# Two edge lists sorted in one pass, part of the scatters beside the experts, and rows of keys broadcast from DRAM

**Trace summary.** The page is one execution under the profiler, slowest core; times in us unless marked ns, Lnnn a source line. Parts: engine busy times, 40 slices in busy tenths (PEclk is TensorE's granted clock), DMA queues, the critical chain, the costliest instruction groups (busy, mean ns, idle before and its releaser), DMA issues. The chain is left out here.

```text
span 5882.4 us, 97841 instructions
## 1 busy us (share of the span) xinstructions
PE 4252.4 (72%) x21872; PEld 3116.7 (53%) x21873; DVE 3721.4 (63%) x12368; ACT 1203.5 (20%) x4133; POOL 3044.6 (52%) x3038
## 2 busy tenths in 40 slices
PE   5999669999952954777747777477764996566194
PEld 2666447777742633555535555355542664455062
DVE  6777548887872334777848778477788774345233
ACT  0333237777741101000010000100000332000010
POOL 0777515555503034777447773577730773776303
PEclk9999999999975976777766776676775555555597
DMA  3000012222213223444334442444420000111223
GB/s 124 6 6 6 31 38 79 74 74 74 74 14 128 65 77 108 120 119 121 68 116 120 121 127 53 121 119 119 127 50 5 1 1 20 30 37 14 91 65 91
DMA packets 225063, 416.78 MB, mean 71 GB/s; under 512 B 70914, under 2 KB 150188, under 8 KB 217644
## 3 DMA queue, kind: packets, MB, share of 16 engines
q0 software_dynamic: 128512, 271.05, 18.4%
q1 hardware_dynamic: 88988, 135.55, 6.6%
q10 hardware_dynamic: 7312, 7.47, 0.4%
HBM read 354.21 MB, written 59.64 MB: 70 GB/s over the span
## 5 line engine op out<-in xcount | busy, mean ns | idle before, releaser
L1499 POOL DMA_INDIRECT att_ring<-gat_table,att_idx x1344 | 1408.6, 1048 | 721.1 <-issue 393.8
L1746 PE MATMUL att_sum_ps<-att_ring,att_pick 128*128 128x260 f32 x2688 | 995.8, 534 | 229.1 <-DVE att_ring L1633 224.6
L1746 PEld LDWEIGHTS att_sum_ps<-att_ring,att_pick 128*128 128x128 f32 x2688 | 676.7, 264 | 429.9 <-DVE gats_acc L1642 195.2
L1642 DVE TENSOR_TENSOR gats_acc<-gats_acc,att_sum_ps 128x260 f32 x1344 | 562.1, 418 | 113.6 <-PE att_sum_ps L1746 93.1
L837 POOL DMA_INDIRECT eqe_got<-table,eqe_idx x448 | 426.6, 952 | 367.3 <-ACT eqe_idx L915 255.7
L1633 DVE TENSOR_TENSOR att_ring<-att_ring 128x256 f32<-128x256 f32 x1344 | 559.7, 417 | 1.3
L922 ACT ACTIVATE eqe_spick<-eqe_pick,recs_rec 128x128 f32<-128x128 f32 x1792 | 546.4, 389 | 35.9 <-PE eqe_sum_ps L977 35.6
L540 POOL DMA_INDIRECT gnn_sorted<-sortg_rec_out,sortg_place_i x420 | 411.7, 980 | 147.4 <-issue 128.8
L1499 POOL DMA_INDIRECT attr_ring<-route_table,attr_idx x320 | 321.1, 1004 | 171.0 <-issue 91.5
L1700 PE MATMUL att_d_ps<-gat_dst,att_od 128*128 x4032 | 349.7, 174 | 60.0 <-DVE att_od L1539 41.4
L977 PEld LDWEIGHTS eqe_sum_ps<-eqe_msg,eqe_spick 128*128 128x128 f32 x2688 | 370.5, 191 | 23.1
(11 more groups left out here) (547 smaller groups left out, 7499.0 us busy)
## 6 DMA issues: line engine op xcount, KB each, us to landing
att_od<-low_row SPq DMA_DIRECT2D x42, 1024.0 KB, 5.6
att_ring<-gat_table,att_idx POOLq DMA_INDIRECT x1344, 2.8
moee_rows<-xs SPq DMA_DIRECT2D x110, 128.0 KB, 2.2
ys<-moee_y SPq DMA_DIRECT2D x110, 128.0 KB, 1.7
moe_w<-in_L_ffn_W SPq DMA_DIRECT2D x24, 512.0 KB
attr_od<-low_row SPq DMA_DIRECT2D x10, 1024.0 KB, 4.9
gat_table<-gatn_row SPq DMA_DIRECT2D x75, 130.0 KB, 2.1
xs<-all_nothing ACTq DMA_DIRECT2D x1, 7296.0 KB, 41.5
```

The source lines that it names most:

```text
L1499: nc.gpsimd.indirect_dma_start(ring[:, k * F:(k + 1) * F], None, table, bass.IndirectOffsetOnAxis(ap=idx[h][:, q * G + t:q * G + t + 1], a ...
L1642: nc.vector.tensor_tensor(dst, dst, sum_ps[t][:, 0:F], ALU.add).then_inc(added, 1)
L1746: nc.tensor.matmul(sum_ps[t][:, 0:F], pick[q % 2][:, t * P:(t + 1) * P], half[h][:, k], start=True, stop=True).then_inc(summed, 1)
```

**Starting point.**

- median of 3 runs: 5883.77 us (5881.12 to 5885.0)
- the profiled execution's own time: 5884.15 us
- its span: 5882.4 us
- TensorE busy: 4252.4 us, 72%
- VectorE busy: 3721.4 us, 63%
- GpSimd busy: 3044.6 us, 52%
- ScalarE busy: 1203.5 us, 20%
- scatters of the first sort: 420, 411.7 us busy, mean 980 ns
- scatters of the second sort: 288, 281.8 us busy, mean 979 ns

**Computes.**

```python
edge_index = jnp.stack([src, dst])
x = x + gnn0(layernorm(x), node_vec1, src, dst, edge_attr_4, edge_attr_8, ...)
x = x + experts8(layernorm(x))
x = x + gat3(layernorm(x), edge_index, ...)
x = x + experts4_routed(layernorm(x), ..., route_edge_index)

# in each graph layer
agg = jax.ops.segment_sum(message(h[src], ...), dst, num_segments=3125)
```

**Change tried.** Both lists are sorted together at the start: 708 tiles go through one histogram and one loop, with the blocks of the second list numbered after those of the first, so block one-hots have 52 columns in place of 26. The rows of keys are an input array in DRAM, loaded to all partitions by one broadcast DMA a step in place of six TensorE products; the block one-hots are turned by products into f32 in place of bf16 transposes. The place is turned into an address for 12 tiles at a time, in place of three. GpSimd scatters straight from the records, without a copy by ScalarE. During the sort it scatters the 420 tiles of the first list and 108 of the second; the other 180 are scattered by GpSimd in the block of the first mixture's experts. The second sort's own stretch is gone; a wait for the scatters stands in its place.

```diff
@@ -227,19 +227,38 @@
-def sort_edges(nc, C, plan, tag, src, dst, attr, sorted_dram, block_of):
...
+class Late:
+    def __init__(self, S, sent):
+        self.place = S.sb("late_place", [P, ROUTE.tiles], I32)
+        self.rec = S.sb("late_rec", [P, ROUTE.tiles * ROUTE.width])
+        self.sent, self.begun = sent, 0
+    def scatter(self, pool, nc, sorted_dram, tiles):
+        W = ROUTE.width
+        for t in range(self.begun, self.begun + tiles):
+            nc.gpsimd.indirect_dma_start(
+                sorted_dram, bass.IndirectOffsetOnAxis(ap=self.place[:, t:t + 1], axis=0),
+                self.rec[:, t * W:(t + 1) * W], None).then_inc(self.sent, 16)
+        self.begun += tiles
+def sort_edges(nc, C, a, late, now, gnn_sorted, route_sorted, block_g, block_r):
+    TG, TR, g = GNN.tiles, ROUTE.tiles, SORT_G
+    KG, KR, WG, WR = GNN.out, ROUTE.out, GNN.width, ROUTE.width
+    T, HB = TG + TR, NB + 1
+    H, B = 2 * HB, RING * g
+    with Scope(nc, "sort") as L:
...
+                sp.dma_start(dst_i[:, 0:TG], a["gnn_dst"]).then_inc(loaded, 16)
+                sp.dma_start(dst_i[:, TG:], a["route_dst"]).then_inc(loaded, 16)
+                sp.dma_start(src_i[:, 0:TG], a["gnn_src"]).then_inc(loaded, 16)
+                sp.dma_start(src_i[:, TG:], a["route_src"]).then_inc(loaded, 16)
+                sp.dma_start(rec[:, :], a["gnn_attr"]).then_inc(loaded, 16)
...
+                nc.vector.tensor_copy(blk[:, 0:TG], blk_i[:, 0:TG])
+                nc.vector.tensor_scalar(blk[:, TG:], blk_i[:, TG:], float(HB), None, ALU.add)
...
-        blkT_ps = [L.ps(f"blkT_ps{s}", [P, 1024], BF16) for s in range(2)]
-        row_ps = [L.ps(f"row_ps{s}", [P, 512]) for s in range(2)]
+        blkT_ps = [L.ps(f"blkT_ps{s}", [P, 512]) for s in range(2)]
+        row = [L.sb(f"row{s}", [P, g * P], I32) for s in range(RING)]
         at_ps = [L.ps(f"at_ps{s}", [P, 512]) for s in range(2)]
         blkT = [L.sb(f"blkT{s}", [P, g * P]) for s in range(2)]
         snap = [L.sb(f"snap{s}", [P, g * P]) for s in range(2)]
         scrap = L.sb("scrap", [P, 2 * g * P])
-        place = [L.sb(f"place{s}", [P, 2 * g]) for s in range(2)]
-        place_i = [L.sb(f"place_i{s}", [P, g], I32) for s in range(RING)]
-        slot = L.sb("slot", [P, 2 * g], I32)
-        within = L.sb("within", [P, g])
-        split = L.sem("split")
-        rec_out = [L.sb(f"rec_out{s}", [P, g * W]) for s in range(RING)]
-        oh2, blkT_made, blkT_copied, rows_made, compared, snapped, counted, looked, added, placed, rec_ready, gate = (
-            L.sem(n) for n in ("oh2", "blkT_made", "blkT_copied", "rows_made", "compared", "snapped", "counted",
-                               "looked", "added", "placed", "rec_ready", "gate"))
+        part = [L.sb(f"part{s}", [P, 2 * g]) for s in range(2)]
+        oh2, blkT_made, blkT_copied, compared, snapped, counted, looked, added, placed, split, ready = (
+            L.sem(n) for n in ("oh2", "blkT_made", "blkT_copied", "compared", "snapped", "counted",
+                               "looked", "added", "placed", "split", "ready"))
         sent = L.sems("sent", RING)
+        row_came = L.sems("row_came", RING)
         V = T // g
+        NI = T // B
 
 
         with nc.Block() as block:
+            @block.sync
+            def _(sp):
+                def fetch(u, s, i):
+                    after(sp, compared, u - 1)
+                    sp.dma_start(row[s][:, :], a["dst_rows"][0, ds(u * (g * P), g * P)].partition_broadcast(P)
+                                 ).then_inc(row_came[s], 16)
+                run_steps(sp, fetch, V, 0)
             @block.vector
             def _(dve):
+                def address(i, s):
+                    if isinstance(i, int) and i < 0:
+                        return
+                    b = ds(i * B, B)
+                    if s == 0:
+                        dve.wait_ge(placed, i * RING + RING)
+                        nc.vector.tensor_copy(place_i[:, b], place[:, b]).then_inc(split, 1)
+                    elif s == 1:
+                        dve.wait_ge(split, i * 3 + 1)
+                        nc.vector.tensor_scalar(over_i[:, b], place_i[:, b], 7, None,
+                                                ALU.arith_shift_right).then_inc(split, 1)
+                    elif s == 2:
+                        dve.wait_ge(split, i * 3 + 2)
+                        nc.vector.scalar_tensor_tensor(place[:, b], over_i[:, b], -float(P), place[:, b],
+                                                       ALU.mult, ALU.add).then_inc(split, 1)
+                    else:
+                        dve.wait_ge(split, i * 3 + 3)
+                        nc.vector.scalar_tensor_tensor(place_i[:, b], place[:, b], float(KG), over_i[:, b],
+                                                       ALU.mult, ALU.add).then_inc(ready, 1)
                 def step(u, s, i):
                     if there(u + 1, V):
 
-                        dve.wait_ge(rows_made, u + 2)
+                        dve.wait_ge(compared, u + 3)
+                        dve.wait_ge(row_came[(s + 1) % RING], (i + (1 + (s + 1) // RING)) * 16)
 
                         after(dve, placed, u)
                         for q in range(g):
                             last = nc.vector.scalar_tensor_tensor(
-                                scrap[:, q * P:(q + 1) * P], row_ps[(s + 1) % 2][:, q * P:(q + 1) * P],
+                                scrap[:, q * P:(q + 1) * P], row[(s + 1) % RING][:, q * P:(q + 1) * P],
                                 key[:, ds((u + 1) * g + q, 1)], C.before[:, :], ALU.is_equal, ALU.mult,
-                                accum_out=place[(s + 1) % 2][:, q:q + 1])
+                                accum_out=part[(s + 1) % 2][:, q:q + 1])
                         last.then_inc(compared, 1)
                     if there(u + 2, V):
 
                         one_hots((s + 2) % RING, (u + 2) * g).then_inc(oh2, 1)
                     if there(u, V):
 
+                        address(i - 1, s)
                         dve.wait_ge(looked, u * g + 3 * g)
                         for q in range(g):
                             last = nc.vector.scalar_tensor_tensor(
                                 scrap[:, (g + q) * P:(g + q + 1) * P], at_ps[s % 2][:, q * P:(q + 1) * P], 1.0,
                                 oh_low[s][:, q * P:(q + 1) * P], ALU.mult, ALU.mult,
-                                accum_out=place[s % 2][:, g + q:g + q + 1])
+                                accum_out=part[s % 2][:, g + q:g + q + 1])
                         last.then_inc(added, 1)
                         dve.wait_ge(added, u + 3)
-                        after(dve, sent[s], i * (16 * g))
-                        nc.vector.tensor_tensor(slot[:, 0:g], place[s % 2][:, 0:g], place[s % 2][:, g:2 * g],
-                                                ALU.add).then_inc(split, 1)
-                        dve.wait_ge(split, u * 3 + 1)
-                        nc.vector.tensor_scalar(slot[:, g:2 * g], slot[:, 0:g], 7, None,
-                                                ALU.arith_shift_right).then_inc(split, 1)
-                        dve.wait_ge(split, u * 3 + 2)
-                        nc.vector.scalar_tensor_tensor(within[:, :], slot[:, g:2 * g], -float(P), slot[:, 0:g],
-                                                       ALU.mult, ALU.add).then_inc(split, 1)
-                        dve.wait_ge(split, u * 3 + 3)
-                        nc.vector.scalar_tensor_tensor(place_i[s][:, :], within[:, :], float(KT), slot[:, g:2 * g],
-                                                       ALU.mult, ALU.add).then_inc(placed, 1)
+                        nc.vector.tensor_tensor(place[:, ds(u * g, g)], part[s % 2][:, 0:g], part[s % 2][:, g:2 * g],
+                                                ALU.add).then_inc(placed, 1)
                 dve.sem_inc(added, 2)
                 dve.sem_inc(compared, 2)
                 run_steps(dve, step, V, 2)
+                for s in range(RING):
+                    address(NI - 1, s)
+                dve.wait_ge(ready, NI)
+                nc.vector.tensor_copy(late.place[:, :], place_i[:, TG:]).then_inc(made, 1)
 
             @block.scalar
             def _(act):
@@ -466,10 +526,6 @@
                 def step(u, s, i):
                     if there(u, V):
                         snapshot(u, s, 0)
-                        after(act, sent[s], i * (16 * g))
-                        nc.scalar.activation(rec_out[s][:, :], rec[:, ds(u * (g * W), g * W)],
-                                             ACT.Copy).then_inc(rec_ready, 1)
                         snapshot(u, s, 1)
                     if there(u + 1, V):
                         act.wait_ge(blkT_made, u + 2)
@@ -502,21 +558,12 @@
                     if there(u + 1, V):
                         pe.wait_ge(oh2, u + 2)
                         for q in range(g):
```

(156 more changed lines are left out.)

**Effect.** The kernel now needs 2.8% less time.

| | before | after |
|---|---|---|
| median | 5884.39 us (5881.12 to 5885.05) | 5713.84 us (5708.59 to 5721.97) |
| ratio to before | | 0.9719 (95% interval 0.9707 to 0.9731) |
| span of the profiled execution | 5882.4 us | 5708.4 us |

The account below looks back on a forecast made before the run. It saw little room on any engine in the sort's loop, with TensorE busy throughout. Terms -460 + 83 + 5 + 263 - 10 = -119 us, shaded to -135, gave 5750 us, range 5690 to 5815.

Parts of the forecast that it names:

- The second sort: Second sort's own stretch, layer norm's end near 4458 us to last scatter near 4918 us: removed from the path, -460 us.
- The longer histogram: First sort's histogram pass: 236 steps of 0.70 us against 140 of 0.59, +83 us; loads and wider setup +5 us.
- The loop, the step that missed: First sort's loop: 236 steps at 3.40 us, 802 us, against 140 at 3.85, 539 us: +263 us.
- hand-over: In a loop step, between snapshot and next count: about 0.3 us stays, so the step loses 0.45 us, not 0.75.
- The scatters: GpSimd: 528 scatters, 676 us, fit in the loop; the other 180, 230 us, fit beside the experts' 237 us.
- The end of the sort: After the first sort's loop: no scatters left behind it, -10 us.
- the shading: On the summed change: shaded from -119 to -135 us, since VectorE no longer waits on rows.
- The rival of the forecast: Sort's loop: late row loads or VectorE and scatters hindering each other, 4.2 us a step, 5955 us in all; slower 0.04.

**Why the prediction was right in direction and size, and where a step missed.**

**The main cause.** The kernel is 171 us faster because the second sort's stretch, 464 us, is gone, while the first sort grew by only 294 us (its sorted records are first loaded at 999.4 us in place of 705.0). That it grew by no more comes from two parts that work only together. One pass over both lists, with the rows of keys still made by TensorE products and all scatters in the sort, took 5914.0 us, 0.7% more than the kernel before: there the first sort grew by 500 us (705.0 to 1205.0), so dropping the second bought nothing. The loop of that kernel had two limits close together: 236 steps of 3.96 us of TensorE, VectorE and ScalarE, and 708 scatters at about 1.30 us on GpSimd, the last of which started 36 us after the loop's last look-up. Loading the rows from DRAM cut the step to 3.25 us. Moving 180 scatters beside the experts took about 234 us (180 x 1.30) off GpSimd's line. With the rows from DRAM alone that kernel took 5896.8 us, with the moved scatters alone 5876.9 us, with both 5713.8 us.

**Direction and size.** Forecast: 5750 us, range 5690 to 5815, faster. Measured: 5713.8 us. The gain was 171 us where 134 was named.

**The second sort.** Forecast as 460 us off the path, read from the end of a layer norm to the last scatter; the stretch from that norm to the router's first gather shrank by 464.4 us. Right.

**The longer histogram.** Forecast: 236 steps of 0.70 us and 5 us for loads and setup, 88 us more. A step took 0.70 us, and all up to the first look-up grew by 84.1 us, 78.5 of them in the histogram pass and 5.6 around it. Right, but for the old step: it was 0.62 us by the products' starts, and not 0.59.

**The loop, the step that missed.** Forecast: of the 0.75 us that the six row products took of a step, only 0.45 us are gained, because 0.3 us of hand-over would remain between the end of ScalarE's snapshot and the next count; 3.40 us a step, 263 us more. In the trace after, that hand-over is 0.05 us (snapshot ends at 504.64, weight load at 504.69), and the step is 3.25 us; the loop grew by 226.7 us. So this term was 36 us too large. With the products put back in the merged loop the step was 3.96 us, so they cost 0.70 of their 0.75 us there. The 0.3 us had no row behind it. In the step before the change TensorE was at work when the snapshots ended: at row products for 0.75 us, or, where a count started 0.34 us after its snapshot, at look-ups. These distances were waits for TensorE, not the cost of a hand-over.

**The scatters.** Forecast: 528 fit into the loop and 180 beside the experts. They did: the last in the loop started at 941.5 us of a loop to 996 us, and the experts' block took 247.6 us against 246.4. The forecast put the cost of moving the 180 at nearly nothing, and that was right: the experts' block took 247.4 us without scatters beside it in the kernel with all of them in the sort. What the move bought it did not say. That kernel took 183 us longer: at 1.30 us, three scatters want 3.9 us, more than the shortened step.

**The end of the sort and the shading.** No scatters behind the loop was put at -10 us, and that stretch fell by 16.5, all of it between the last look-up and the first load of sorted records (19.8 us before, 3.4 after). A further -16 us was taken for VectorE no longer waiting on rows. No such gain shows: in the changed loop none of TensorE's waits is put down to VectorE, and in the old one VectorE waited for TensorE's rows (120 us in 137 waits). That the shading made up for nearly half of the loop's 36 us was luck, the right sign for the wrong reason. The other stages together differ by -7.1 + 3.2 us. From the first store of an attention table to the last product of the three attention layers it was 2150.9 us before and 2137.9 us after, but 2145.5 us with all scatters back in the sort, 2142.7 us with the row products back and 2138.4 us with both, where that code is the same; what moves it is not settled, and the change is not shown to.

**The rival of the forecast.** It was that rows would come late or VectorE and scatters hinder each other, at 4.2 us a step. The step was 3.25 us: the loads of rows ended a wait only once, of 2.3 us, though 236 loads of 192 KB raised the DMA engines' share in the loop from 0.04 to 0.26, and scatters kept their pace of 1.30 us (1.29 in the old loop).

**What to carry to other kernels.**

Where a loop is set by a chain of engines and a queue beside it asks for nearly as much time, work out both per step (here 3.96 us and 3 x 1.30 us): lowering one gains almost nothing until the other comes down too, and each then seems to be worth the whole gain. A stage that is moved saves its length only if the stage that takes it up has room; look for an engine that is idle elsewhere (GpSimd beside the experts) rather than for one that is less busy. Take the cost of a hand-over from a place where the receiving engine stands idle, not from one where it was busy with the work that will go.

**What the runs showed of the hardware.**

The old loop took the same time at either level of TensorE's granted clock. The first sort ran at a granted clock of 1.00 (2.4 GHz), the second at 0.50 (1.2 GHz), here a stretch of each (busy us and instructions of TensorE, its weight loads, VectorE, ScalarE and GpSimd; then granted clock, DMA share, GB/s):

```profile
400.00:600.00 200.00, 200.00 (x931) 132.85 (x931) 146.44 (x932) 67.69 (x258) 151.93 (x155) 1.00 0.04 6
...
4600.00:4700.00 100.00, 100.00 (x467) 66.52 (x467) 73.21 (x463) 32.92 (x129) 75.13 (x77) 0.50 0.02 1
```

Look-ups of both in the trace of the kernel before, by tile (min/median/max ns, first and last start):

```profile
L492 PE MATMUL sortg_at_ps<-sortg_snap,sortg_blkT x840: 416/496/578, 143.9 to 685.2; 26*128 26x128 f32 x168
```

```profile
L492 PE MATMUL sortr_at_ps<-sortr_snap,sortr_blkT x576: 416/496/578, 4537.2 to 4908.2; 26*128 26x128 f32 x192
```

That is 541.3 / 140 = 3.87 us a step and 371.0 / 96 = 3.86 us. The scatters on GpSimd asked for nearly as much in both, about 1.3 us each, but TensorE's own work didn't change either: the look-ups have the same durations, and the six row products had a median of 311 ns and took 0.75 us from their first weight load to the next count in both sorts. So the second sort could be moved without a term for the clock.

A scatter of 128 records held GpSimd for 958 ns in the median, of 16 floats as of 2 floats, with 0.30 us to the next one; the data of those of 2 floats landed 2.5 us after issue. So neither the bytes nor the landing set the pace of the scatters, but the time on GpSimd. The Trainium skill, in "Perfetto Trace Analysis", section "DMA Instruction — SWDGE (GPSIMD)", says that the profiled end of such an instruction is the moment when the last descriptor is generated, not when the data has moved. The trace agrees as to the data: 0.96 us busy against 2.5 us to landing.
